# Stack loads issued in two halves, and three TensorE jobs put at other positions of a step

## The chip, the core and the metric

One Trainium2 chip, of which the program uses one core. The time is device microseconds of one launch. The engines that compute are TensorE (PE; its weight loads stand as PEld in the profile), VectorE (DVE), ScalarE (ACT) and GpSimd (POOL); SyncE (SP) issues nearly all transfers.

## The reference, cut to what matters

Two pre-norm transformer layers over x of 32 batches x 256 rows x 128 columns, float32:

```python
x = x + attn0(layernorm(x))         # 16 heads of 8, softmax over 256 keys
x = x + ffn0(layernorm(x))          # 8 experts: hidden 32, the one with the least
                                    # reconstruction loss per batch gives the adapter
x = x + attn1(layernorm(x))         # the same heads with rotary embedding, causal
x = x + ffn1(layernorm(x))          # sigmoid(xr Wr) * (relu(xk Wk)^2 Wv), with the row before
```

The attention is softmax(q k^T / sqrt(8)) v, head by head, then a projection. The feed-forward network of layer 0 computes the reconstruction of each expert and its mean squared loss, takes the expert with the least loss for each batch, and adds that expert's adapter (128 to 64 to 128, with relu) to a base projection.

## The kernel before

A batch of one layer is an *item*; there are 64, and a loop over *steps* g runs them as a pipeline. In step g, item g is in its second scoring, exponential and weighing ("b" scores, probabilities, output); item g+2 is in its first scoring ("a" scores, for the row maxima); item g+3 has its stacks loaded (LOAD); item g+4 is projected to q and k (PROJECT); item g+5 is normalised; item g+1 carries its maxima over (CARRY), and item g-1 is divided, projected out and added to x (DONE). The feed-forward jobs of layer 0 are done for batches 2 to 6 items behind, those of layer 1 for batches 32 items and a few more behind. Steps 0 to 31 are *kind 0* (layer 0 leads), steps 32 to 63 *kind 1*. In the first four steps the losses of the feed-forward network are not there yet; in the last four of kind 0 the projected item is already one of layer 1; the first five of kind 1 have feed-forward jobs of layer 0 left.

A step has 16 *positions* in kind 0 and 12 in kind 1. At each position p PE scores one chunk of a (L1074, two heads into a PSUM bank; causal chunks with a mask, L1071) and one chunk of b (L1097); DVE takes the maxima of the a chunk (L783), ACT the exponential of the b chunk (L593). Two banks alternate for each: chunk c of a waits for the maxima of c-2, chunk c of b for the exponential of c-2. All other jobs are put at positions by the table `AT` (one dictionary for each kind, and one for the steps behind the last item); each engine's `step` goes through the positions and issues what the table puts there, in the order in which its code names the jobs. On PE, at a position, that order is: TX (L1138), the chunk of a, the chunk of b, F_GRAM, LAST_PV, the other weighings, F_TX, QK, F_LOSS (L1299, L1301), TOUT (L1228), TMAX (L1205), V in kind 1, F_UP, TBACK (L1243), M_KR, F_H, M_TX, Y, V in kind 0, M_V, F_DOWN (L1311). On ACT the exponential comes first, then F_HID, OUT, MOVE_MAX (L656) and the rest.

The weighing of an item (`weigh`, L1120) is in four blocks of eight float32 matmuls, 32 output columns wide each, so that four lie beside each other in the array. Block k waits for the probabilities of its last chunk; blocks 0 to 2 stand three positions (`PV_AFTER`) behind that chunk: 6, 10, 14 in kind 0, and 5, 8, 11 in kind 1; block 3 stands at LAST_PV of the next step. Other jobs with few output columns are F_GRAM (32), F_LOSS (1), TMAX (48) and F_DOWN (64). All other matmuls have 128.

The maxima: DVE's maxima of an item are split by POOL into three bfloat16 parts, transposed by PE (TMAX) into bank `m0` in kind 0 and `m1` in kind 1, moved to SBUF by ACT (MOVE_MAX, L656, semaphore `maxT_ready`), and carried by a transfer of SP (`carry_max`, L364 to L366) into rows 72 to 74 of `qstack`; the b scores of the next step wait for it. In kind 0 TOUT uses `m0` too, and so `transpose_out` waits for `maxT_ready` of the step; in kind 1 `transpose_back` (TBACK) does.

The stacks: q and k, split into three bfloat16 parts, are written to a scratch in DRAM (`store_parts`, L397) and read back as stacks of 72 rows (`load_stacks`): for each of the three thirds one DMA into `qstack` (L357) and one into `kstack` (L358), 24 rows of all 16 heads each. All six tell one semaphore, `stacks_loaded`, and the first chunk of a waits for all of them. In SP's order a step is: load_stacks, store_result, carry_max, load_adapter, store_parts, then the loads of x and of late weights in the first steps.

Of the kernel before, what the change touches and what calls it, by code (L numbers as in the profile page):

```python
# [9 lines left out]
NB, T, D = 32, 256, 128  # L10
P = 128
NT = T // P
H, HD = 16, 8
NPART = 3
KROWS = NPART * NPART * HD
MROWS = NPART
PIECE = 4
EPS = 1e-5

# [70 lines left out]
class Signals:  # L90


    def __init__(self, sem, causal):
        self.stats_done, self.meanvar_done, self.vareps_done, self.rstd_done = map(
            sem, ("stats_done", "meanvar_done", "vareps_done", "rstd_done"))
        self.xn_done, self.xnT_in_psum, self.xnT_ready = sem("xn_done"), sem("xnT_in_psum"), sem("xnT_ready")
        self.qk_in_psum = sem("qk_in_psum")
        self.halves_swapped, self.sines_done = (sem("halves_swapped"), sem("sines_done")) if causal else (None, None)
        self.qk_moved = sem("qk_moved")
        self.qk_ready = sem("qk_ready") if causal else self.qk_moved  # L100
        self.part_rounded, self.part_taken, self.parts_ready = (
            sem("part_rounded"), sem("part_taken"), sem("parts_ready"))
        self.parts_stored, self.stacks_loaded = sem("parts_stored"), sem("stacks_loaded")
        self.v_in_psum, self.v_ready = sem("v_in_psum"), sem("v_ready")
        self.a_scored, self.a_maxed = sem("a_scored"), sem("a_maxed")
        self.msplit_step, self.mparts_ready = sem("msplit_step"), sem("mparts_ready")
        self.maxT_in_psum, self.maxT_ready, self.maxrow_loaded = (
            sem("maxT_in_psum"), sem("maxT_ready"), sem("maxrow_loaded"))
        self.b_scored, self.exp_done = sem("b_scored"), sem("exp_done")
        self.probs_ready = sem("probs_ready") if causal else self.exp_done  # L110
        self.pv_done, self.out_moved, self.out_in_psum = sem("pv_done"), sem("out_moved"), sem("out_in_psum")
        self.recip_done, self.normed = sem("recip_done"), sem("normed")
        self.back_in_psum, self.back_moved = sem("back_in_psum"), sem("back_moved")
        self.y_in_psum, self.x_updated = sem("y_in_psum"), sem("x_updated")
        self.x_biased = None if causal else sem("x_biased")


class Layer:


    def __init__(self, index, layers, causal, w, sem):
        self.index, self.layers, self.causal, self.w = index, layers, causal, w
        if causal:
            self.a_chunks = [(0, range(4 * c, 4 * c + 4), P) for c in range(4)]
            self.a_chunks += [(1, range(2 * c, 2 * c + 2), T) for c in range(8)]
        else:
            self.a_chunks = [(qt, range(2 * c, 2 * c + 2), T) for qt in range(NT) for c in range(8)]

        self.b_chunks, self.block_last = [], []
        for region in range(2):  # L130
            for ab in range(2):
                for kt in range(NT):
                    if causal and kt == 1:
                        self.b_chunks.append((region, ab, kt, range(4), P))
                    else:
                        self.b_chunks += [(region, ab, kt, range(2), 0), (region, ab, kt, range(2, 4), 0)]
                self.block_last.append(len(self.b_chunks) - 1)
        self.NA, self.NBC, self.NK = len(self.a_chunks), len(self.b_chunks), len(self.block_last)
        self.block_of = [next(k for k in range(self.NK) if self.block_last[k] >= c) for c in range(self.NBC)]
        self.sig = Signals(lambda nm: sem(f"a{index}_{nm}"), causal)  # L140

    def probs_at(self, n, c):
# [10 lines left out]

AT = (
    dict(F_GRAM=2, TX=1, LAST_PV=2, F_TX=3, QK=4, TMAX=5, F_LOSS=5, TOUT=7, F_UP=8, TBACK=10,
         F_H=11, Y=12, V=13, F_DOWN=15, PV_AFTER=3, M_KR=None, M_TX=None, M_V=None,
         STATS=2, F_MOMENTS=3, CENTRE=4, COSINES=6, ROPE_SUM=7, F_EXPERT=6, DIVIDE=8, F_UPDATE=9,
         F_STATS=10, F_BIAS=12, UPDATE=13, F_CENTRE=14,
         M_MIXED=None, M_GATE=None, M_CENTRE=None, M_STATS=None,
         F_HID=0, MOVE_X=2, OUT=3, F_MOVE_X=4, MOVE_Q=5, MOVE_K=6, SWAP=5, MOVE_MAX=6, ROUND1=7, ROUND2=9, MOVE_BACK=10,  # L160
         F_RELU=13, MOVE_V=14, M_ACT=None, M_SQUARE=None, M_MOVE_X=None,
         SPLIT=0, RSTD=3, BIAS=12, SINES=6, REST1=8, REST2=10, F_RSTD=12, M_RSTD=None, M_DELTA=None),
    dict(TX=0, F_DOWN=1, F_GRAM=1, F_TX=2, M_V=2, LAST_PV=2, QK=3, F_LOSS=3, V=4, TOUT=6, TMAX=7, F_UP=8, M_TX=8,
         TBACK=10, M_KR=9, F_H=10, Y=11, PV_AFTER=3,
         M_STATS=0, STATS=1, F_STATS=1, M_CENTRE=4, F_MOMENTS=2, M_GATE=3, M_MIXED=6, F_EXPERT=4, COSINES=5,
         F_CENTRE=6, DIVIDE=7, ROPE_SUM=8, F_UPDATE=9, CENTRE=9, F_BIAS=11, UPDATE=11,
         M_SQUARE=0, MOVE_X=1, F_HID=2, OUT=3, F_MOVE_X=3, SWAP=4, MOVE_Q=4, MOVE_K=4, MOVE_V=5, MOVE_MAX=8,
         M_MOVE_X=9, ROUND1=9, MOVE_BACK=10, M_ACT=10, ROUND2=11, F_RELU=11,
         REST2=0, M_DELTA=1, F_RSTD=4, SPLIT=3, SINES=5, RSTD=6, M_RSTD=2, REST1=10, BIAS=11),

# [3 lines left out]
                        "F_MOVE_X", "SWAP", "MOVE_Q", "MOVE_K", "MOVE_V", "MOVE_MAX", "ROUND1", "MOVE_BACK", "ROUND2",  # L174
                        "F_RELU", "REST2", "F_RSTD", "SPLIT", "SINES", "RSTD", "REST1", "BIAS")),
         M_STATS=0, M_MIXED=1, M_CENTRE=3, M_GATE=4, M_DELTA=0, M_RSTD=1, M_SQUARE=0, M_ACT=2, M_MOVE_X=4,
         M_KR=1, M_V=2, M_TX=3, PV_AFTER=3),
)


def network(nc, a, out, x_sb, w, mem, column):
# [5 lines left out]
    NLOADS = 2 * NPART  # L187
# [3 lines left out]
    with ctx:  # L191
# [3 lines left out]
        def sem(nm):  # L195
            return ctx.enter_context(nc.semaphore(nm))

        def bank(nm):
            return ctx.enter_context(nc.psum_tensor(nm, [P, 512], F32))

        qstack, kstack, vpad, f_hx, f_hidT, f_up, m_xnT = (
            mem[nm] for nm in ("qstack", "kstack", "vpad", "f_hx", "f_hidT", "f_up", "m_xnT"))
# [81 lines left out]
        apart = sem("apart")  # L284
# [44 lines left out]

        @block.sync  # L330
        def _(sp):
            def stack_rows(n, first):

                ap = scratch[n, first, :, :]
                return bass.AP(ap.tensor, ap.offset, [[H * T, NPART * HD], [1, H * T]])

            def load_stacks(it):
                sig = it.layer.sig

                old = it.before(4)  # L340
                if old:
                    sp.wait_ge(old.layer.sig.b_scored, old.count(old.layer.NBC))
                    sp.sem_inc(apart, 1)
                else:

                    sp.wait_ge(filled, it.place() + 1)
                    sp.sem_inc(apart, 1)
                sp.wait_ge(sig.parts_stored, it.count(32))
                sp.sem_inc(apart, 1)

                last = it.before(1)
                if last:
                    sp.wait_ge(last.layer.sig.stacks_loaded, last.count(16 * NLOADS))
                    sp.sem_inc(apart, 1)
                for third in range(NPART):
                    rows = slice(third * NPART * HD, (third + 1) * NPART * HD)
                    sp.dma_start(qstack[rows, it.n, :], stack_rows(it.n, 0)).then_inc(sig.stacks_loaded, 16)  # L357
                    sp.dma_start(kstack[rows, it.n, :], stack_rows(it.n, NPART + third))\  # L358
                        .then_inc(sig.stacks_loaded, 16)

            def carry_max(it):
                sig = it.layer.sig
# [24 lines left out]
            def store_parts(it):  # L387
                sig = it.layer.sig
                sp.wait_ge(sig.parts_ready, it.count())
                sp.sem_inc(apart, 1)  # L390

                old = it.before(4)
                if old:
                    sp.wait_ge(old.layer.sig.stacks_loaded, old.count(16 * NLOADS))
                    sp.sem_inc(apart, 1)
                for slot, first, count in ((0, 0, 2 * NPART), (2 * NPART, NPART, NPART - 1)):
                    sp.dma_start(scratch[it.n, slot:slot + count, :, :].rearrange("a p t -> p a t"),  # L397
                                 parts[:, first:first + count, :]).then_inc(sig.parts_stored, 16)
# [657 lines left out]
        def _(pe):  # L1056
            def score_a(it, c):
                layer, sig = it.layer, it.layer.sig
                if c == 0:
                    pe.wait_ge(sig.stacks_loaded, it.count(16 * NLOADS))  # L1060
                qt, heads, keys = layer.a_chunks[c]

                last = it.before(1)
                if c >= 2:
# [306 lines left out]
            def step(S):  # L1371
                at = AT[S.table()]
                it, scored, head, done = S.item(0), S.item(SCORE), S.item(PROJECT), S.item(DONE)
                for p in range(positions(S)):
# [7 lines left out]
                        f_gram(S.ffn(-4))  # L1382
                    if p == at["LAST_PV"] and done:
                        weigh(done, done.layer.NK - 1)
                    if it:
                        for k in range(it.layer.NK - 1):
                            if p == it.layer.block_last[k] + at["PV_AFTER"]:
                                weigh(it, k)
                    if p == at["F_TX"] and S.ffn(-3):
                        f_transpose_x(S.ffn(-3), S)  # L1390
                    if p == at["QK"] and head:
# [167 lines left out]
```

## Time and profile before

| what | us |
|---|---|
| time, median of 3 runs | 1184.78 (1184.27 to 1194.33) |
| the profiled execution | 1181.86 |
| its span (first to last instruction) | 1180.2 |
| TensorE busy | 1130.0 |
| VectorE busy | 952.5 |
| ScalarE busy | 815.2 |
| GpSimd busy | 588.1 |

A row of the timeline is a start in us from the start of the span, a length in us, engine, line, operation, what is written from what, and in brackets how long the engine was idle before it and what ended that. Matmuls overlap: the next one starts before the modelled end of the one before, so start to start is what a job costs on PE, not its length.

### The profile page before, as it was taken

Reading aid. Unit: us, or ns where it says so; the run is one execution under the profiler, and the core shown is the slowest. Engines: PE = TensorE matmul, PEld = TensorE weight load, DVE = VectorE, ACT = ScalarE, POOL = GpSimd, SP = SyncE. Lnnn points to the kernel's source line nnn. Section 1 sums busy time; section 2 is a strip of 40 time slices with the busy share of each in tenths; the row PEclk is TensorE's granted clock in tenths of the full one; section 3 lists DMA queues with packets and bytes.
Section 4 is the critical chain, followed back from the end, with each engine's and each line's share of the span. In section 5 each row is a group of like instructions: output and inputs, shape, how many; then the busy total and the mean of one; then the engine's idle time right before and its main releaser. Section 6 shows DMA issues by size and latency. Waiting matters only on the chain. (4 is left out here: it accounts for less than half of the span.)

```text
span 1180.2 us, 37303 instructions
## 1 busy us (share of the span) xinstructions
PE 1130.0 (96%) x13132; PEld 809.1 (69%) x13132; DVE 952.5 (81%) x2399; ACT 815.2 (69%) x1793; POOL 588.1 (50%) x1131
## 2 busy tenths in 40 slices
PE   3999999999999999999999998999999999999995
PEld 2466677677777777777666676777777777777664
DVE  4878888888888888888886777889889998888753
ACT  2278767777777777767766666777777777777672
POOL 4433233232333323233232666777777777777662
PEclk9999999999999999999999999999999999999998
DMA  5865443434434343443424234445454555454400
GB/s 148 215 154 143 101 109 87 114 84 104 101 86 117 89 103 94 94 108 83 115 69 115 71 97 94 111 116 122 119 122 117 128 128 124 112 126 118 98 17 18
DMA packets 113707, 126.06 MB, mean 107 GB/s; under 512 B 15697, under 2 KB 103922, under 8 KB 104306
## 3 DMA queue, kind: packets, MB, share of 16 engines
q1 hardware_dynamic: 113090, 123.41, 43.2%
q8 instruction: 105, 1.72, 0.7%
q14 instruction: 80, 0.66, 0.2%
q10 hardware_dynamic: 432, 0.27, 0.1%
HBM read 84.32 MB, written 37.75 MB: 103 GB/s over the span
## 5 line engine op out<-in xcount | busy, mean ns | idle before, releaser
L593 ACT ACTIVATE probs<-b 128x512 f32<-128x512 f32 x896 | 530.0, 597 | 279.3 <-PE b L1097 275.1
L783 DVE TENSOR_REDUCE negmax<-a 128x2 f32<-128x512 f32 (+1 forms) x896 | 600.8, 682 | 126.4 <-PE a L1074 118.3
L1074 PE MATMUL a<-kstack,qstack 72*128 72x256 bf16 (+1 forms) x2048 | 353.5, 265 | 12.9 <-DMA kstack<-parts_scratch 9.3
L1097 PE MATMUL b<-qstack,kstack 75*128 75x256 bf16 (+1 forms) x2048 | 344.4, 259 | 2.2 <-ACT probs L593 1.8
L1074 PEld LDWEIGHTS a<-kstack,qstack 72*128 72x128 bf16 x2048 | 174.2, 99 | 123.2 <-DVE negmax L783 49.2
L1120 PE MATMUL o<-probs,vpad 128*32 128x256 f32 (+1 forms) x4096 | 246.7, 358 | 2.1 <-POOL probs L461 2.1
L461 POOL TENSOR_SCALAR_AFFINE_SELECT probs<-probs 128x256 f32<-128x256 f32 (+1 forms) x384 | 184.4, 489 | 80.9 <-ACT probs L593 77.8
L1097 PEld LDWEIGHTS b<-qstack,kstack 75*128 75x128 bf16 x2048 | 182.2, 97 | 27.4 <-ACT probs L593 5.3
L472 POOL TENSOR_TENSOR resid<-qk,parts 128x512 f32<-128x512 f32 x64 | 76.1, 1189 | 187.8 <-ACT parts L642 187.7
L1120 PEld LDWEIGHTS o<-probs,vpad 128*32 128x32 f32 x4096 | 109.3, 109 | 81.0 <-issue 16.2
L1071 PE MATMUL a<-mask,ident_bf 128*128 128x256 bf16 (+1 forms) x384 | 119.4, 311 | 2.2 <-DMA kstack<-parts_scratch 2.2
L478 POOL TENSOR_TENSOR parts<-resid,parts 128x512 bf16<-128x512 f32 x64 | 74.0, 1156 | 32.4 <-ACT parts L647 32.4
L487 POOL CAST mparts<-negmax 128x32 bf16<-128x32 f32 x64 | 13.4, 209 | 99.1 <-DVE negmax L783 99.1
L1071 PEld LDWEIGHTS a<-mask,ident_bf 128*128 128x128 bf16 x384 | 37.4, 97 | 25.7 <-issue 8.5
L502 POOL TENSOR_SCALAR vareps<-meanvar 128x2 f32<-128x2 f32 x64 | 18.0, 282 | 73.4 <-DVE meanvar L799 73.4
L525 POOL TENSOR_TENSOR roped<-roped,w_late 128x512 f32<-128x512 f32 x32 | 34.8, 1089 | 36.6 <-ACT roped L635 36.6
L506 POOL TENSOR_TENSOR rstd<-vareps,w_first 128x2 f32<-128x2 f32 x64 | 46.0, 720 | 11.7 <-POOL vareps L502 7.5
L868 DVE TENSOR_TENSOR x_sb<-m,x_sb 128x256 f32<-128x256 f32 x64 | 26.9, 420 | 29.5 <-PE m L1250 29.5
L642 ACT ACTIVATE parts<-qk 128x512 bf16<-128x512 f32 x64 | 40.0, 626 | 14.1 <-DVE qk L844 13.8
L647 ACT ACTIVATE parts<-resid 128x512 bf16<-128x512 f32 x64 | 41.1, 642 | 9.0 <-POOL resid L472 9.0
L821 DVE TENSOR_SCALAR xn<-x_sb,meanvar,rstd 128x128 f32<-128x128 f32 x128 | 38.9, 346 | 6.5 <-POOL rstd L506 6.5
L1288 PE MATMUL mt<-f_hx 128*32 128x32 f32 (+1 forms) x2048 | 42.9, 236 | 0.0
(137 smaller groups left out, 1684.5 us busy)
## 6 DMA issues: line engine op xcount, KB each, us to landing
qstack<-parts_scratch SPq DMA_DIRECT2D x192, 192.0 KB
kstack<-parts_scratch SPq DMA_DIRECT2D x192, 192.0 KB
parts_scratch<-parts SPq DMA_DIRECT2D x64, 384.0 KB, 2.6
parts_scratch<-parts SPq DMA_DIRECT2D x64, 128.0 KB, 2.5
out_dram<-x_sb SPq DMA_DIRECT2D x32, 128.0 KB, 7.0
x_sb<-in_x_dram SPq DMA_DIRECT2D x7, 512.0 KB, 4.2
qstack<-maxT SPq DMA_DIRECT2D x64, 24.0 KB
w_late<-in_w_late_dram SPq DMA_DIRECT2D x2, 672.5 KB, 5.7
```

The lines of the kernel that those rows point to most:

```text
L461: nc.gpsimd.affine_select(out=tile, in_=tile, compare_op=ALU.is_ge, fill=0.0, base=0, pattern=[[0, n], [1, P]], channel_multiplier=-1)\
L472: nc.gpsimd.tensor_tensor(resid[:, :, :], qk[:, :, :], parts[:, 0::NPART, :], ALU.subtract).then_inc(sig.part_taken, 1)
L478: nc.gpsimd.tensor_tensor(parts[:, 2::NPART, :], resid[:, :, :], parts[:, 1::NPART, :], ALU.subtract).then_inc(sig.parts_ready, 1)
L506: nc.gpsimd.tensor_tensor(inverse[:, n, :], spread[:, n, :], w["neghalf"][:, 0:NT], ALU.pow)\
L593: nc.scalar.activation(probs[:, layer.probs_at(it.n, c), :], bank_b[c % 2][:, :], ACT.Exp)\
L647: nc.scalar.activation(parts[:, 1::NPART, :], resid[:, :, :], ACT.Copy).then_inc(sig.part_rounded, 1)
L783: nc.vector.tensor_reduce(out=negmax[:, it.n % 2, qt, heads[0]:heads[-1] + 1], in_=bank_a[c % 2][:, :].rearrange("p (h k) -> p h k", k=key ...
L1071: nc.tensor.matmul(masked, w["ident_bf"][:, :], w["mask"][:, 0:len(heads), :], start=True, stop=False, skip_group_check=True)
L1074: mm = nc.tensor.matmul(ps[:, i * keys:(i + 1) * keys], qstack[0:KROWS, it.n, h * T + qt * P:h * T + qt * P + P], kstack[0:KROWS, it.n, h ...
L1097: mm = nc.tensor.matmul(bank_b[c % 2][:, i * nq:(i + 1) * nq], kstack[0:KROWS + MROWS, it.n, h * T + kt * P:h * T + kt * P + P], qstack[0: ...
L1120: mm = nc.tensor.matmul(bank_o[32 * j:32 * j + 32, region * T + q0:(region + 1) * T], vpad[:, it.n % 2, kt, h * 32:(h + 1) * 32], probs[:, ...
L1288: mm = nc.tensor.matmul(mt[e * HE:(e + 1) * HE, g * GW + lo:g * GW + lo + width], f_hx[:, n, t, own:own + HE], f_hx[:, n, t, at:at + width ...
```

## The change

- Each of the six stack DMAs becomes two, one for heads 0 to 7 and one for heads 8 to 15; the six lower ones are issued first. Two semaphores take the place of one. The first chunk of a waits for the lower half alone, the first chunk with head 8 for the upper half. What waited for all loads (the next load_stacks and store_parts) waits for both semaphores.
- `PV_AFTER` goes; `weighed_at` names the positions of blocks 0 to 2: in kind 0 5, 10, 14 (5 was 6), in kind 1 5, 8, 11 as before.
- In kind 0, F_DOWN goes from position 15 to 14.
- In kind 1, TMAX goes from 7 to 8 and MOVE_MAX from 8 to 9. In kind 0 both stay (5 and 6), and so does TOUT (7).

```diff
+HALF = H * T // 2
...
+        self.stacks_loaded = [sem("lower_stacks_loaded"), sem("upper_stacks_loaded")]
...
+        self.weighed_at = {5: 0, 8: 1, 11: 2} if causal else {5: 0, 10: 1, 14: 2}
...
-         F_H=11, Y=12, V=13, F_DOWN=15, PV_AFTER=3, M_KR=None, M_TX=None, M_V=None,
+         F_H=11, Y=12, V=13, F_DOWN=14, M_KR=None, M_TX=None, M_V=None,
...
-    dict(TX=0, F_DOWN=1, F_GRAM=1, F_TX=2, M_V=2, LAST_PV=2, QK=3, F_LOSS=3, V=4, TOUT=6, TMAX=7, F_UP=8, M_TX=8,
-         TBACK=10, M_KR=9, F_H=10, Y=11, PV_AFTER=3,
+    dict(TX=0, F_DOWN=1, F_GRAM=1, F_TX=2, M_V=2, LAST_PV=2, QK=3, F_LOSS=3, V=4, TOUT=6, TMAX=8, F_UP=8, M_TX=8,
+         TBACK=10, M_KR=9, F_H=10, Y=11,
...
-         M_SQUARE=0, MOVE_X=1, F_HID=2, OUT=3, F_MOVE_X=3, SWAP=4, MOVE_Q=4, MOVE_K=4, MOVE_V=5, MOVE_MAX=8,
+         M_SQUARE=0, MOVE_X=1, F_HID=2, OUT=3, F_MOVE_X=3, SWAP=4, MOVE_Q=4, MOVE_K=4, MOVE_V=5, MOVE_MAX=9,
...
                 last = it.before(1)
                 if last:
-                    sp.wait_ge(last.layer.sig.stacks_loaded, last.count(16 * NLOADS))
-                    sp.sem_inc(apart, 1)
-                for third in range(NPART):
-                    rows = slice(third * NPART * HD, (third + 1) * NPART * HD)
-                    sp.dma_start(qstack[rows, it.n, :], stack_rows(it.n, 0)).then_inc(sig.stacks_loaded, 16)
-                    sp.dma_start(kstack[rows, it.n, :], stack_rows(it.n, NPART + third))\
-                        .then_inc(sig.stacks_loaded, 16)
+                    for loaded in last.layer.sig.stacks_loaded:
+                        sp.wait_ge(loaded, last.count(16 * NLOADS))
+                        sp.sem_inc(apart, 1)
+                for half in range(2):
+                    heads = slice(half * HALF, (half + 1) * HALF)
+                    for third in range(NPART):
+                        rows = slice(third * NPART * HD, (third + 1) * NPART * HD)
+                        sp.dma_start(qstack[rows, it.n, heads], stack_rows(it.n, 0, half))\
+                            .then_inc(sig.stacks_loaded[half], 16)
+                        sp.dma_start(kstack[rows, it.n, heads], stack_rows(it.n, NPART + third, half))\
+                            .then_inc(sig.stacks_loaded[half], 16)
...
-                if c == 0:
-                    pe.wait_ge(sig.stacks_loaded, it.count(16 * NLOADS))
                 qt, heads, keys = layer.a_chunks[c]
+                if qt == 0 and heads[0] % (H // 2) == 0:
+                    pe.wait_ge(sig.stacks_loaded[heads[0] // (H // 2)], it.count(16 * NLOADS))
...
-                    if it:
-                        for k in range(it.layer.NK - 1):
-                            if p == it.layer.block_last[k] + at["PV_AFTER"]:
-                                weigh(it, k)
+                    if it and p in it.layer.weighed_at:
+                        weigh(it, it.layer.weighed_at[p])
```

## Rows read from the trace of the kernel before

**Rows 1.** The page's first part: busy time, share of the span, instructions of PE.

```profile
PE 1130.0 (96%) x13132; PEld 809.1 (69%) x13132; DVE 952.5 (81%) x2399; ACT 815.2 (69%) x1793; POOL 588.1 (50%) x1131
```

**Rows 2.** The timeline of PE, positions 5 to 7 of a layer-0 step (start, length).

```profile
420.39 0.38 PE L1097 MATMUL b<-qstack,kstack 75*128 75x256 bf16 x2
420.70 0.24 PE L1299 MATMUL mt<-neg_expert,f_rowloss 128*1 128x8 f32 x4
...
420.93 0.29 PE L1205 MATMUL m<-ident_bf,mparts 128*48 128x128 bf16 x2
...
421.38 0.38 PE L1097 MATMUL b<-qstack,kstack 75*128 75x256 bf16 x2
421.70 1.07 PE L1120 MATMUL o<-probs,vpad 128*32 128x256 f32 x16
422.70 0.39 PE L1074 MATMUL a<-kstack,qstack 72*128 72x256 bf16 x2
422.93 0.38 PE L1097 MATMUL b<-qstack,kstack 75*128 75x256 bf16 x2
423.15 0.60 PE L1228 MATMUL m<-w_first,outT 128*128 128x128 f32 x4
```

**Rows 3.** The timeline of ACT in the same step, position 6.

```profile
421.80 0.60 ACT L593 ACTIVATE probs<-b 128x512 f32<-128x512 f32 x1
422.30 0.36 ACT L656 ACTIVATE maxT<-m 48x256 bf16<-48x256 bf16 x1
```

**Rows 4.** The timeline of all engines, step 29, one of layer 0's last four.

```profile
591.99 0.36 ACT L656 ACTIVATE maxT<-m 48x256 bf16<-48x256 bf16 x1
...
592.50 0.63 PE L1228 MATMUL m<-w_first,outT 128*128 128x128 f32 x4 [0.35 <-ACT maxT L656]
```

**Rows 5.** The timeline of PE: position 15, and positions 0 and 2 behind it.

```profile
431.79 0.39 PE L1074 MATMUL a<-kstack,qstack 72*128 72x256 bf16 x2
...
432.91 0.39 PE L1074 MATMUL a<-kstack,qstack 72*128 72x256 bf16 x2
...
434.15 0.39 PE L1074 MATMUL a<-kstack,qstack 72*128 72x256 bf16 x2
```

**Rows 6.** The timeline of DVE over the same positions: maxima of 15, of 0 to 2.

```profile
432.22 0.69 DVE L783 TENSOR_REDUCE negmax<-a 128x2 f32<-128x512 f32 x1
433.41 1.89 DVE L783 TENSOR_REDUCE negmax<-a 128x2 f32<-128x512 f32 x3 [0.50 <-PE a L1074]
```

**Rows 7.** The timelines of DVE (maxima of 5 and 6, of 7) and PE (`a` of 10).

```profile
420.83 1.45 DVE L783 TENSOR_REDUCE negmax<-a 128x2 f32<-128x512 f32 x2
...
423.13 0.69 DVE L783 TENSOR_REDUCE negmax<-a 128x2 f32<-128x512 f32 x1
...
425.36 0.38 PE L1074 MATMUL a<-kstack,qstack 72*128 72x256 bf16 x2
```

**Rows 8.** The timeline of all engines in a layer-1 step, positions 9 to 11.

```profile
877.45 0.60 ACT L593 ACTIVATE probs<-b 128x512 f32<-128x512 f32 x1 [0.85 <-PE b L1097]
...
878.22 0.68 DVE L783 TENSOR_REDUCE negmax<-a 128x2 f32<-128x512 f32 x1
...
878.71 0.38 PE L1243 MATMUL m<-w_first,weighed 128*128 128x128 f32 x2
...
878.96 0.28 PE L1071 MATMUL a<-mask,ident_bf 128*128 128x256 bf16 x1
```

**Rows 9.** SP's waits (us, times, longest), and the timeline around the first score.

```profile
SPq L364 <- ACT maxT L656: 299.9, 63, 10.8
...
18.47 0.32 SPq L357 DMA_DIRECT2D qstack<-parts_scratch  x1
...
27.54 0.61 PE L1074 MATMUL a<-kstack,qstack 72*128 72x256 bf16 x2 [9.35 <-DMA kstack<-parts_scratch]
```

**Rows 10.** The page's DMA issues (KB, us to landing); PE's timeline at layer 1's position 0.

```profile
parts_scratch<-parts SPq DMA_DIRECT2D x64, 384.0 KB, 2.6
...
881.61 0.38 PE L1097 MATMUL b<-qstack,kstack 75*128 75x256 bf16 x2
```

More of the change, by code:

```diff
@@ L102, in __init__ @@
             sem("part_rounded"), sem("part_taken"), sem("parts_ready"))
-        self.parts_stored, self.stacks_loaded = sem("parts_stored"), sem("stacks_loaded")
+        self.parts_stored = sem("parts_stored")
+        self.stacks_loaded = [sem("lower_stacks_loaded"), sem("upper_stacks_loaded")]
         self.v_in_psum, self.v_ready = sem("v_in_psum"), sem("v_ready")
@@ L176 @@
          M_STATS=0, M_MIXED=1, M_CENTRE=3, M_GATE=4, M_DELTA=0, M_RSTD=1, M_SQUARE=0, M_ACT=2, M_MOVE_X=4,
-         M_KR=1, M_V=2, M_TX=3, PV_AFTER=3),
+         M_KR=1, M_V=2, M_TX=3),
 )
@@ L331, in _, with stack_rows @@
         def _(sp):
-            def stack_rows(n, first):
+            def stack_rows(n, first, half):
                 ap = scratch[n, first, :, :]
-                return bass.AP(ap.tensor, ap.offset, [[H * T, NPART * HD], [1, H * T]])
+                return bass.AP(ap.tensor, ap.offset + half * HALF, [[H * T, NPART * HD], [1, HALF]])
             def load_stacks(it):
@@ L393, in store_parts @@
                 if old:
-                    sp.wait_ge(old.layer.sig.stacks_loaded, old.count(16 * NLOADS))
-                    sp.sem_inc(apart, 1)
+                    for loaded in old.layer.sig.stacks_loaded:
+                        sp.wait_ge(loaded, old.count(16 * NLOADS))
+                        sp.sem_inc(apart, 1)
                 for slot, first, count in ((0, 0, 2 * NPART), (2 * NPART, NPART, NPART - 1)):
```

## The prediction

> **What bounds the kernel now.** I read the page's first part, then the timeline of one repeated step, engine by engine. The page puts TensorE (PE) at 96% of the span [rows 1]: a job taken off it pays, and a wait put in front of it costs, unless something else binds at that place. So I looked for the places inside a step where PE does wait, and for those where it nearly does.
>
> The reader is to see three things. First, around positions 5 to 8 of a layer-0 step PE's starts follow each other without a hole [rows 2]. Second, ScalarE (ACT) moves the transposed maxima (L656) right behind the exponential of position 6 [rows 3], and the transposition of the attention output (L1228, TOUT) waits for exactly that move, because both use the PSUM bank `m0`. In the step shown the move ends at 422.30 + 0.36 = 422.66 and L1228 starts at 423.15: some 0.3 us to spare after the hand-over. In one of the last four layer-0 steps, where other ACT jobs stand before that exponential, the spare is gone and PE stands still: L656 ends at 591.99 + 0.36 = 592.35, L1228 starts at 592.50 and its row names the wait [rows 4]. So this hand-over costs 0.15 us. Third, the step's other tight place is position 2: its score `a` at 434.15 starts 0.05 after the first maximum of a group of three ends on VectorE (DVE), 433.41 + 0.69 = 434.10 [rows 5, 6].
>
> **The change, part by part.**
>
> *Block 0 of the weighing goes from position 6 to 5 of layer 0.* In PE's order it now stands behind `b` of position 5 and ahead of the losses (L1299) and the maxima's transposition (L1205, TMAX), and all three stand ahead of `a` and `b` of position 6. Before, `b` to the losses took 420.70 - 420.39 = 0.31, the losses 0.23, L1205 to `b` of position 6 0.45, and the weighing 422.70 - 421.70 = 1.00 [rows 2]. After, the weighing starts at 420.70. The losses are tiny matmuls of a tile as narrow as the weighing's; no row shows them right behind one, so what they add there is bounded by 0 (they run while the weighing ends) and 0.23. I take 0, as their output and weights depend on nothing in the weighing. Then L1205 starts at 421.70 instead of 420.93, and `b` of position 6 at 422.15 instead of 421.38.
>
> What is late next: ACT's exponential of position 6 starts 0.42 behind its `b` (421.38 to 421.80), L656 starts 0.50 behind that and takes 0.36 [rows 2, 3]. After: 422.57, 423.07, end 423.43. MOVE_MAX and TOUT keep positions 6 and 7 in layer 0's table. PE, rid of the weighing at position 6, is ready for TOUT at 422.15 + 0.22 + 0.45 = 422.82; it gets it at 423.43 + 0.15 = 423.58, against 423.15 before. So position 7 ends 0.43 later, though PE has less to do. Behind the waiting L1228 are queued all later jobs of PE, and DVE and ACT wait for those; positions 8 to 14 keep their spacing.
>
> *F_DOWN (L1311) goes from position 15 to 14.* Behind a `b`, a narrow tile starts 0.31 later, a full-width job 0.22 (422.93 to 423.15): the move saves one such entry, 0.09. But `a` of position 15 then stands behind it, 0.45 before `a` of position 0 (432.91) as in 422.70 to 423.15: at 432.91 + 0.43 - 0.09 - 0.45 = 432.80. Its maximum follows 0.43 behind (431.79 to 432.22), at 433.23, the next 0.60 later, and ends at 434.52; `a` of position 2 at 434.57, late by 0.42 [rows 5, 6]. Without the move it would be late by 0.43. Price 0, bounds -0.09 and +0.1.
>
> *TMAX of layer 1 goes from 7 to 8, its move on ACT from 8 to 9.* PE saves an entry of 0.09 ahead of position 9. But `a` of position 11 (878.96) starts 0.06 after a DVE maximum ends (878.22 + 0.68 = 878.90) [rows 8], and DVE's work does not move; the gain turns into waiting. The moved L656 would follow the exponential of position 9: 877.45 + 0.50 = 877.95, end 878.31, with the hand-over 878.46; the transposition back (L1243), which waits for it, stands at 878.71 [rows 8]. Spare 0.25: price 0, bounds -0.09 and +0.1 for each of 27 steps without feed-forward jobs.
>
> *The stack loads in two halves.* Twelve DMA issues on SP instead of six, with the same bytes. At 0.32 us each the six more take 2 us of SP's step; its wait for L656 is 299.9 us over 63 steps, 4.8 each [rows 9]: hidden there. If that cover went, 2 us of issues would delay the maxima's row. That row, in layer 1 issued behind L656 (now about 878.4), must land before `b` of position 0 at 881.61, 3.2 us later; the nearest landing on the page is 2.6 us [rows 10]. Price 0, with little spare. The added semaphore waits are for transfers long landed. The gain is where the loads are waited for: the first score starts at 27.54 after a wait of 9.35, the first issue being at 18.47 [rows 9]. If half of these 9.1 us goes, the score comes 4.5 earlier; if 2.6 of landing is fixed, 3.2; and the upper half, landing near 27.5 as before, is asked for four chunks later. I take 3.0, bounds 0 and 4.5; PE binds behind it, so it should survive.
>
> *Sum.* Layer 0 has 24 steps with all of this: 24 x 0.43 = 10.3. The three steps before them, without losses, have the same order of jobs (1.2 together, bounds 0 and 2). The four last wait for L656 already; what remains is a later start of the maxima of position 6: 0.8, bounds 0 and 1.8. The start: -3.0. Together +9.3 on the profiled execution's 1181.9 (span 1180.2): 1191.2. That execution is 2.9 below the median of the three runs; against the median it is 1194.1.
>
> **A rule weighed.** A narrow tile starts 0.31 behind a `b`, a full-width job 0.22 [rows 2]; the merged jobs lose such entries. The Trainium skill says in TensorEngine Tiling, Key Properties, that a change of tiling mode drains the engine. By that rule, with nothing else binding, fewer changes are a gain throughout; that is the second rival below, worked out from rows.
>
> **The rivals.** *L1228 does not wait, but DVE binds.* For it: the spare of 0.3 us. Against: the sum above uses it up. PE then reaches position 7 earlier by 0.33 (2.31 from 420.39 to 422.70 becomes 0.31 + 1.00 + 0.45 + 0.22). DVE's two maxima end at 420.83 + 1.45 = 422.28 and the next starts 0.85 later [rows 7]. After, the maximum of position 6 begins 0.43 behind its `a`, at 422.36, and ends at 423.05; the next two begin at 423.90 and 424.50, and `a` of position 10 may start at 424.50 + 0.69 + 0.06 = 425.25 against 425.36: about 0.1 a step is left. 1184.8 - 2.4 - 3.0 = 1179.4.
>
> *Every merged job pays in full*, faster where I say slower: 24 x (0.33 + 0.09) = 10.1, 27 x 0.09 = 2.4 and 3.0 at the start: 1169.3. It decides if L656 is done by 422.67, so that L1228 follows at 422.82, and if DVE is ready. Against it stand the maxima that PE waits for at positions 2 and 11.
>
> *Slower still.* The losses wait for the weighing's end: 0.23 more on 24 steps, 5.5: 1199.6. Or the maxima's row of layer 1 lands late, say by 0.3, on 27 steps, 8.1: 1202.2.
>
> *The split gives nothing at the start*: 1197.1. The Trainium skill says in DMA: Bandwidth & Descriptors, Rules for kernel authors, that two transfers to disjoint partition halves are not worth it, since they share the same DMA engines. By it the whole lands no sooner; here the halves are columns, and the first score needs only one.
>
> **How the numbers follow.** The forecast 0.50, its own range 1189 to 1199 (bounds of the small terms); DVE binding 0.12; all merges paying 0.11; slower still 0.20; nothing at the start 0.07. The predicted time is the forecast's, 1194. Eight in ten need the cases from 1179 to nearly the slowest: 1174 to 1203. One per cent (11.8 us, about what a measurement of this kernel can tell from no change) puts the borders at 1173 and 1196.6. Faster: the merges, and a little of DVE binding, 0.12. Slower: the slower case 0.20, the upper quarter of the forecast 0.12, half of the last rival 0.03: 0.35. Within: 0.53.
>
> **What would show it.** In the profile after: steady layer-0 steps 0.43 longer; L1228 with an idle time before it that names L656; L656 behind a later exponential; layer-1 steps of the same length, `a` of position 11 still behind DVE; the first score near 24.5 with a DMA wait near 6. I am wrong if L1228 follows `b` of position 7 without a hole, if layer-1 steps change by more than 0.1, or if PE waits for the maxima's row at position 0.

## The result and the profile after

| what | before | after |
|---|---|---|
| time, median (us) | 1185.69 (1181.98 to 1194.33, 6 runs) | 1200.07 (1196.85 to 1201.33, 6 runs) |
| ratio to before, 95% interval | | 1.0105 (1.0072 to 1.0139) |
| the profiled execution (us) | 1181.86 | 1200.58 |
| its span (us) | 1180.2 | 1198.5 |

The changed kernel is slower by about 1.05%. In its listing the lines of PE, ACT and DVE stand ten further down: the weighing is L1130 (was L1120), the losses L1309 and L1311, TMAX L1215, TOUT L1238, MOVE_MAX L666, the score `a` L1084 and its mask L1081, `b` L1107, the maxima L793, F_DOWN L1321.

The page's first part, to be read beside [rows 1]: PE works as long as before, DVE and ACT a little less. The time did not come from work.

```profile
PE 1130.1 (94%) x13094; PEld 816.4 (68%) x13132; DVE 947.2 (79%) x2399; ACT 809.5 (68%) x1793; POOL 588.6 (49%) x1131
```

PE's waits name what it came from: TOUT (L1238) waits for the maxima's move (L666) on 31 of the 32 layer-0 steps (step 0 has no TOUT), 18.3 us in all (0.7 us on two before). Columns: who waits for whom, us in total, times, longest.

```profile
PE m L1238 <- ACT maxT L666: 18.3, 31, 0.6
...
PE a L1084 <- DMA kstack<-parts_scratch: 6.1, 2, 5.7
...
PE b L1107 <- DMA qstack<-maxT: 1.4, 4, 0.6
```

The timeline of PE, positions 5 to 7 of the same layer-0 step as [rows 2]:

```profile
428.93 0.38 PE L1107 MATMUL b<-qstack,kstack 75*128 75x256 bf16 x2
429.24 1.07 PE L1130 MATMUL o<-probs,vpad 128*32 128x256 f32 x16
430.13 0.25 PE L1309 MATMUL mt<-neg_expert,f_rowloss 128*1 128x8 f32 x4
430.23 0.19 PE L1311 MATMUL mt<-twice_bd2T,f_xsum 128*1 128x8 f32 x2
430.36 0.29 PE L1215 MATMUL m<-ident_bf,mparts 128*48 128x128 bf16 x2
430.58 0.39 PE L1084 MATMUL a<-kstack,qstack 72*128 72x256 bf16 x2
430.81 0.38 PE L1107 MATMUL b<-qstack,kstack 75*128 75x256 bf16 x2
431.03 0.38 PE L1084 MATMUL a<-kstack,qstack 72*128 72x256 bf16 x2
431.25 0.38 PE L1107 MATMUL b<-qstack,kstack 75*128 75x256 bf16 x2
432.23 0.63 PE L1238 MATMUL m<-w_first,outT 128*128 128x128 f32 x4 [0.60 <-ACT maxT L666]
```

And ACT there, beside [rows 3]:

```profile
431.23 0.60 ACT L603 ACTIVATE probs<-b 128x512 f32<-128x512 f32 x1 [0.92 <-PE b L1107]
431.72 0.36 ACT L666 ACTIVATE maxT<-m 48x256 bf16<-48x256 bf16 x1
```

The chain is plain: weighing, losses, TMAX, `b` of position 6 (430.81), its exponential (431.23), the maxima's move (431.72 to 432.08), and 0.15 later TOUT (432.23). The last `b` ahead of it started 0.98 earlier, where a full-width job follows a `b` after 0.22 [rows 2]: PE loses 0.76 there. From TOUT to the TOUT of the next step it is 432.23 to 451.43, 19.20, against 423.15 to 441.79, 18.64, in the kernel before: +0.56.

At the start, beside [rows 9], the first score, the first chunk with the upper half, and the first exponential (54.60 before):

```profile
23.96 0.61 PE L1084 MATMUL a<-kstack,qstack 72*128 72x256 bf16 x2 [5.65 <-DMA kstack<-parts_scratch]
...
27.26 0.61 PE L1084 MATMUL a<-kstack,qstack 72*128 72x256 bf16 x2 [0.45 <-DMA kstack<-parts_scratch]
...
51.55 0.60 ACT L603 ACTIVATE probs<-b 128x512 f32<-128x512 f32 x1 [1.81 <-PE b L1107]
```

Where the profiled executions part, from the first exponential of a step to that of the next:

| stretch | after minus before (us) |
|---|---|
| start to the first exponential | -3.05 |
| steps 0 to 3 | +0.85, +0.66, +0.67, +0.50 |
| step 4 | +0.48 |
| steps 5 to 27 | +0.56 each, 12.9 |
| steps 28 to 31 | +0.27, +0.23, +0.31, +0.26 |
| all up to the first layer-1 step (step 32) | +14.0 |
| step 36 | +2.9 |
| the other layer-1 steps and the end | +1.4 |

The profiled executions are 18.3 apart (spans), the medians 14.4; the profiled execution of the kernel before is 3.8 below its median. The last two rows are small against the one above them, but not simple. A repeated layer-1 step takes 15.66 instead of 15.59. Step 36 is taken up under the hardware, below. Near the end PE of the kernel before waited 2.18 us for stack loads in one step, at 1116.30; the kernel after does not, and it has four short waits for the maxima's row instead (1.4 us, above).

### The profile page after: what moved, and what is told of

It reads as the page before. It is cut to its first block and busy times, and to the rows that moved or that the text cites. A ratio compares the mean times of both kernels' runs of the same rounds, so it can differ in the third digit from the quotient of the medians.

```text
span 1198.5 us, 37836 instructions
## 1 busy us (share of the span) xinstructions
PE 1130.1 (94%) x13094; PEld 816.4 (68%) x13132; DVE 947.2 (79%) x2399; ACT 809.5 (68%) x1793; POOL 588.6 (49%) x1131
## 5 line engine op out<-in xcount | busy, mean ns | idle before, releaser
L793 DVE TENSOR_REDUCE negmax<-a 128x2 f32<-128x512 f32 (+1 forms) x896 | 596.8, 681 | 147.9 <-PE a L1084 143.7
L1084 PE MATMUL a<-kstack,qstack 72*128 72x256 bf16 (+1 forms) x2048 | 353.7, 265 | 12.9 <-DMA kstack<-parts_scratch 6.1
L1107 PE MATMUL b<-qstack,kstack 75*128 75x256 bf16 (+1 forms) x2048 | 344.8, 260 | 4.3 <-ACT probs L603 2.5
L1130 PE MATMUL o<-probs,vpad 128*32 128x256 f32 (+1 forms) x4096 | 246.7, 359 | 2.2 <-POOL probs L471 2.2
L1084 PEld LDWEIGHTS a<-kstack,qstack 72*128 72x128 bf16 x2048 | 176.5, 99 | 103.1 <-DVE negmax L793 26.1
L1107 PEld LDWEIGHTS b<-qstack,kstack 75*128 75x128 bf16 x2048 | 182.3, 97 | 30.5 <-ACT probs L603 6.4
L482 POOL TENSOR_TENSOR resid<-qk,parts 128x512 f32<-128x512 f32 x64 | 76.1, 1189 | 204.7 <-ACT parts L652 204.7
L1130 PEld LDWEIGHTS o<-probs,vpad 128*32 128x32 f32 x4096 | 109.3, 109 | 81.2 <-issue 16.1
L1081 PE MATMUL a<-mask,ident_bf 128*128 128x256 bf16 (+1 forms) x346 | 105.0, 303 | 1.5 <-DVE negmax L793 0.2
L497 POOL CAST mparts<-negmax 128x32 bf16<-128x32 f32 x64 | 13.4, 209 | 113.9 <-DVE negmax L793 113.9
L1081 PEld LDWEIGHTS a<-mask,ident_bf 128*128 128x128 bf16 x384 | 37.5, 98 | 25.7 <-issue 14.5
L1260 PE MATMUL m<-l_wo_heads,weighedT 128*128 128x128 f32 x256 | 42.9, 291 | 0.5 <-ACT weighedT L684 0.5
```

Source lines behind the costliest of these rows:

```text
L482: nc.gpsimd.tensor_tensor(resid[:, :, :], qk[:, :, :], parts[:, 0::NPART, :], ALU.subtract).then_inc(sig.part_taken, 1)
L793: nc.vector.tensor_reduce(out=negmax[:, it.n % 2, qt, heads[0]:heads[-1] + 1], in_=bank_a[c % 2][:, :].rearrange("p (h k) -> p h k", k=key ...
L1081: nc.tensor.matmul(masked, w["ident_bf"][:, :], w["mask"][:, 0:len(heads), :], start=True, stop=False, skip_group_check=True)
L1084: mm = nc.tensor.matmul(ps[:, i * keys:(i + 1) * keys], qstack[0:KROWS, it.n, h * T + qt * P:h * T + qt * P + P], kstack[0:KROWS, it.n, h ...
L1107: mm = nc.tensor.matmul(bank_b[c % 2][:, i * nq:(i + 1) * nq], kstack[0:KROWS + MROWS, it.n, h * T + kt * P:h * T + kt * P + P], qstack[0: ...
L1130: mm = nc.tensor.matmul(bank_o[32 * j:32 * j + 32, region * T + q0:(region + 1) * T], vpad[:, it.n % 2, kt, h * 32:(h + 1) * 32], probs[:, ...
```

## The experiments

Theory: the weighing put ahead of the losses and TMAX pushes the maxima's move behind a later exponential, and TOUT waits for that move. Rivals: the twice as many stack DMAs, the moves of F_DOWN and TMAX, or the merged jobs themselves cost the time. The fifth and sixth experiments ask for the two sizes that the forecast had not: 0.13 more a layer-0 step, and 0.07 a layer-1 step. The length of a step is taken from one TOUT (layer 0) or one TBACK (layer 1) to the next in a repeated step.

### Block 0 of the weighing back at position 6

```diff
-        self.weighed_at = {5: 0, 8: 1, 11: 2} if causal else {5: 0, 10: 1, 14: 2}
+        self.weighed_at = {5: 0, 8: 1, 11: 2} if causal else {6: 0, 10: 1, 14: 2}
```

> The changed kernel with block 0 of the weighing put back to position 6 of layer 0; the split loads and the moves of F_DOWN, TMAX and MOVE_MAX stay. Theory (the weighing ahead of the losses and TMAX pushes MOVE_MAX back, and TOUT waits for it): the steady layer-0 step goes from 19.20 back to 18.64, PE's wait of TOUT for the maxima's move (31 times, 18.3 us in all) goes, the first exponential stays near 51.6, layer-1 steps stay at 15.66; the time comes to about 1183, 1 to 4 below the kernel before. Rival (the twice as many stack DMAs slow the steps of layer 0, or F_DOWN's move does): the layer-0 step stays near 19.1 and the time near 1197.

Measured: 1183.77 us, ratio to the kernel before 0.9983 (0.9965 to 1.0001). Layer-0 step 18.62 (419.50 to 438.12), the wait of TOUT for the move back to 0.7 us on two steps, as in the kernel before, first exponential at 50.94, layer-1 step 15.67. All else that the change does was still in this kernel: block 0's place alone makes the loss.

### The split loads alone

The kernel before with the loads, semaphores and waits of the change, and none of the moved jobs.

> The kernel before with the split loads alone; no job of PE or ACT is moved. Theory: the first exponential comes 3.05 earlier than in the kernel before (51.55), layer-0 steps 18.64 as before; layer-1 steps 15.66, if the 0.07 that they lost comes from the added wait for the upper half. Rival: layer-1 steps 15.59, as in the kernel before, if the 0.07 comes from TMAX and MOVE_MAX one position later. Time 1182 to 1185 by both; if the whole loss came from the loads, 1195 or more.

Measured: 1182.07 us, ratio 0.9976 (0.9953 to 0.9999). First exponential at 51.62, layer-0 step 18.64, layer-1 step 15.67. So the split loads bring the start's 3 us and cost the 0.07 a layer-1 step. Beside the kernel above, which differs by the moves of F_DOWN (layer 0) and of TMAX and MOVE_MAX (layer 1) only, those moves are worth 0.02 a layer-0 step (18.64 to 18.62) and nothing in layer 1 (15.67 both).

### Block 0 alone

```diff
-                            if p == it.layer.block_last[k] + at["PV_AFTER"]:
+                            if p == it.layer.block_last[k] + at["PV_AFTER"] - (k == 0 and not it.layer.causal):
```

in the kernel before, and nothing else.

> The kernel before with block 0 of layer 0's weighing at position 5 alone; loads in one piece, all other jobs in their old places. Theory: the steady layer-0 step is 19.20 as in the changed kernel, the first exponential at 54.6 and layer-1 steps at 15.59 as in the kernel before; time 16 to 18 above the kernel before. Rival (the loss needs the split loads or the other moves beside it): a step nearer to 18.64 and less than 8 above.

Measured: 1203.14 us, ratio 1.0133 (1.0095 to 1.0170); layer-0 step 19.21, first exponential 55.06, layer-1 step 15.59. The wait stands in PE's list as in the changed kernel (in the numbering of the kernel before):

```profile
PE m L1228 <- ACT maxT L656: 18.3, 31, 0.6
```

One part done alone gives the loss, one part undone takes it away. The rivals that put it on the loads or on the other moves fall.

### The maxima's move ahead of the exponential

In layer 0 MOVE_MAX goes from 6 to 5, and in ACT's code its line goes behind the moves of q and k, so that it is the last job of position 5.

```diff
-         F_HID=0, MOVE_X=2, OUT=3, F_MOVE_X=4, MOVE_Q=5, MOVE_K=6, SWAP=5, MOVE_MAX=6, ROUND1=7, ROUND2=9, MOVE_BACK=10,
+         F_HID=0, MOVE_X=2, OUT=3, F_MOVE_X=4, MOVE_Q=5, MOVE_K=6, SWAP=5, MOVE_MAX=5, ROUND1=7, ROUND2=9, MOVE_BACK=10,
...
-                    if p == at["MOVE_MAX"] and S.item(CARRY):
-                        move_max(S.item(CARRY), max_bank(S))
...
+                    if p == at["MOVE_MAX"] and S.item(CARRY):
+                        move_max(S.item(CARRY), max_bank(S))
                     if p == at["ROUND1"] and head:
```

> The changed kernel with the maxima's move on ACT in layer 0 at position 5, behind the move of q and so ahead of the exponential of position 6; the weighing stays at 5. Theory: the move no longer stands behind an exponential that the merged jobs push back, so TOUT does not wait; PE reaches position 8 about 0.2 earlier than in the kernel before, and VectorE takes that back at the chunks that wait for its maxima: the steady layer-0 step is 18.45 to 18.64, the time 1179 to 1185. Rival: the loss comes from the merged jobs themselves (the losses and TMAX right behind the weighing), and the step stays at 19.0 or more, the time above 1194.

Measured: 1180.19 us, ratio to the kernel before 0.9965 (0.9944 to 0.9985); layer-0 step 18.41, just under the 18.45 to 18.64 expected. The timeline of PE and ACT in a layer-0 step of this kernel, with the TOUT of the step behind it:

```profile
418.49 0.29 PE L1215 MATMUL m<-ident_bf,mparts 128*48 128x128 bf16 x2
...
419.39 0.38 PE L1107 MATMUL b<-qstack,kstack 75*128 75x256 bf16 x2
419.61 0.60 PE L1238 MATMUL m<-w_first,outT 128*128 128x128 f32 x4
...
438.02 0.60 PE L1238 MATMUL m<-w_first,outT 128*128 128x128 f32 x4
...
418.88 0.38 ACT L666 ACTIVATE maxT<-m 48x256 bf16<-48x256 bf16 x1 [0.44 <-PE m L1215]
419.36 0.60 ACT L603 ACTIVATE probs<-b 128x512 f32<-128x512 f32 x1
```

ACT waits 0.44 for TMAX, in a hole that it had anyway (0.92 ahead of that exponential in the changed kernel), the move ends at 419.26, and TOUT follows `b` after 0.22 with no wait. The weighing is still at position 5, so it was not the merged jobs that lost the time, but the exponential ahead of the move. And the merge itself is worth something once nothing waits for it: 18.41 against 18.62 with the weighing at 6, 0.21 a step. PE shows no idle time over most of such a step (start and end of the stretch, its length, PE busy and records, granted clock, DMA share, GB/s):

```profile
417.00:435.00 18.00, 18.00 (x236) 1.00 0.34 91
```

That does not say that PE waits for nothing. Matmuls overlap, and a short wait hides behind the modelled end of the matmul before it. At positions 1 and 2 `a` still follows DVE:

```profile
411.30 0.38 PE L1148 MATMUL m<-w_first,xn 128*128 128x128 f32 x2
411.59 0.39 PE L1084 MATMUL a<-kstack,qstack 72*128 72x256 bf16 x2
411.82 0.38 PE L1107 MATMUL b<-qstack,kstack 75*128 75x256 bf16 x2
412.19 0.39 PE L1084 MATMUL a<-kstack,qstack 72*128 72x256 bf16 x2
...
410.84 2.48 DVE L793 TENSOR_REDUCE negmax<-a 128x2 f32<-128x512 f32 x4 [0.55 <-PE a L1084]
```

The first of these four maxima ends at 410.84 + 0.69 = 411.53, the second 0.60 later at 412.13, and an `a` starts 0.06 behind each. What the merge saves at positions 5 to 7 is not lost there, for the step is 0.21 shorter.

In layer 0's last four steps the move at 5 does not help. From one first exponential to the next they are 0.23 to 0.30 longer than before, as in the changed kernel. TOUT's wait for the move is gone there, and PE waits for DVE instead. DVE starts its maximum of position 6 late, behind the early weighing, and has the rotary jobs of a layer-1 item to do as well. In step 29, the wait and that maximum:

```profile
590.33 0.39 PE L1084 MATMUL a<-kstack,qstack 72*128 72x256 bf16 x2 [0.59 <-DVE negmax L793]
...
586.46 0.69 DVE L793 TENSOR_REDUCE negmax<-a 128x2 f32<-128x512 f32 x1 [0.96 <-PE a L1084]
```

### The losses one position later

```diff
-    dict(F_GRAM=2, TX=1, LAST_PV=2, F_TX=3, QK=4, TMAX=5, F_LOSS=5, TOUT=7, F_UP=8, TBACK=10,
+    dict(F_GRAM=2, TX=1, LAST_PV=2, F_TX=3, QK=4, TMAX=5, F_LOSS=6, TOUT=7, F_UP=8, TBACK=10,
```

> The changed kernel with the losses (F_LOSS) at position 6 of layer 0 instead of 5, so that TMAX follows the weighing directly. Theory (the losses do not run while the weighing ends; weighing, losses and TMAX are 0.89 + 0.23 from start to start, and weighing and TMAX alone 1.00): TMAX, the maxima's move and TOUT come 0.12 earlier and the losses lie in TOUT's wait: the steady layer-0 step is 19.08 instead of 19.20. Rival (the losses cost nothing where they stand, and the 0.13 beyond the forecast comes from elsewhere): 19.20. The time moves by 3 at most.

Measured: 1195.65 us in its one run; layer-0 step 19.08 (430.07 to 449.15), as the theory had it. The time is 4.4 below the median of the changed kernel, where 3 at most was expected; step 36, taken up under the hardware, is 2.8 shorter in this trace. PE there:

```profile
427.19 1.07 PE L1130 MATMUL o<-probs,vpad 128*32 128x256 f32 x16
428.19 0.29 PE L1215 MATMUL m<-ident_bf,mparts 128*48 128x128 bf16 x2
...
430.07 0.63 PE L1238 MATMUL m<-w_first,outT 128*128 128x128 f32 x4 [0.27 <-ACT maxT L666]
```

Weighing to TMAX is 1.00 without the losses between, and 429.24 to 430.36 = 1.12 with them (timeline of the kernel after, above): 0.89 for the weighing with a job of one column behind it, and 0.23 for the losses. So the losses do not run in the weighing's shadow; they save 0.11 of its 1.00 and cost their own 0.23. The net 0.12 is what the step gets back here.

### A second satisfied wait, and the wait one chunk earlier

The changed kernel with one more wait where layer 1 already waits for the upper half:

```diff
+                    if layer.causal and heads[0]:
+                        pe.wait_ge(sig.stacks_loaded[0], it.count(16 * NLOADS))
```

> The changed kernel with one more wait in layer 1, right behind the wait for the upper half of the stacks: for the lower half, which the first chunk has long waited for. Theory (the 0.07 that layer-1 steps lost is what a satisfied wait costs on PE at the chunk that follows VectorE's maximum directly): the steady layer-1 step goes from 15.66 to about 15.73. Rival (the 0.07 comes from the twice as many transfers): 15.66 stays.

Measured: 1198.82 us in its one run, layer-1 step 15.67 (864.86 to 880.53), where the theory had 15.73: no change, so the price is not one for each wait. What it is shows in the records of PE's queue. The kernel after has these for the two lines on which `a` waits for the maxima (L1075 for those of the same item, L1077 for those of the item before):

```profile
L1075 PEldq EVENT_SEMAPHORE  x64: 51/51/51, 26.8 to 1134.7; - x64
...
L1077 PEldq EVENT_SEMAPHORE  x63: 51/51/51, 36.9 to 1132.2; - x63
```

The first group has one record for each of the 64 items: the chunk that waits for the upper half and for the maxima. In the kernel before, that line has no record at all. So with a second wait beside it the wait for the maxima becomes an instruction of its own, 51 ns long, behind DVE's end; a third wait makes no second record (the kernel with three has 64 as well). In the next kernel layer 1 waits for the upper half one chunk earlier, at chunk 1, where the wait for the maxima is for an older chunk; it also has the move at 5.

```diff
-                if qt == 0 and heads[0] % (H // 2) == 0:
-                    pe.wait_ge(sig.stacks_loaded[heads[0] // (H // 2)], it.count(16 * NLOADS))
+                if c == 0:
+                    pe.wait_ge(sig.stacks_loaded[0], it.count(16 * NLOADS))
+                if c == (1 if layer.causal else 4):
+                    pe.wait_ge(sig.stacks_loaded[1], it.count(16 * NLOADS))
```

> The kernel with the maxima's move at position 5, and with the wait for the upper half asked one chunk earlier in layer 1, where PE does not follow VectorE directly (chunk 1 instead of 2). Theory (the wait itself is the cost): layer-1 steady step 15.59 instead of 15.66, layer-0 step 18.42; time about 1.6 below the kernel with the move at 5 alone, 1177 to 1180, and 5 to 8 below the kernel before. Rival (the transfers are the cost): 15.66, no difference to the move at 5 alone.

Measured: 1181.57 us on a chip on which the kernel before took 1187.97, ratio 0.9957 (0.9941 to 0.9974): faster than both kernels of the case, and within its interval the same as the move at 5 alone. The time is 6.4 below the kernel before, as expected (5 to 8), but above the 1177 to 1180 named. Layer-1 step 15.59 (859.14 to 874.73), with all the transfers still there, so the rival that puts the 0.07 on them falls. The records went where the wait went: 32 fewer at chunks of layer 1 behind their own maxima, 32 more (95 instead of 63) at chunk 1:

```profile
L1077 PEldq EVENT_SEMAPHORE  x32: 51/51/51, 26.5 to 580.8; - x32
...
L1079 PEldq EVENT_SEMAPHORE  x95: 51/51/51, 36.8 to 1110.9; - x95
```

The end of the first maximum of a group on DVE and the start of `a` of chunk 2, first in the kernel after:

```profile
883.97 0.69 DVE L793 TENSOR_REDUCE negmax<-a 128x4 f32<-128x512 f32 x1 [0.30 <-PE a L1084]
...
884.81 0.38 PE L1081 MATMUL a<-mask,ident_bf 128*128 128x512 bf16 x1
```

and in this one:

```profile
862.32 0.69 DVE L793 TENSOR_REDUCE negmax<-a 128x4 f32<-128x512 f32 x1 [0.30 <-PE a L1086]
...
863.07 0.39 PE L1083 MATMUL a<-mask,ident_bf 128*128 128x512 bf16 x1
```

884.81 is 0.15 behind the end at 884.66; 863.07 is 0.06 behind 863.01, as in [rows 8] for another chunk. That hand-over is 0.09 longer with the wait beside it, and a whole step 0.07.

### Halves for the first item alone

The move at 5, with halves and the second wait for the first item only; every later item's stacks come in one piece.

```diff
-                for half in range(2):
-                    heads = slice(half * HALF, (half + 1) * HALF)
+                for half in range(2 if it.place() == 0 else 1):
+                    wide = HALF if it.place() == 0 else 2 * HALF
+                    heads = slice(half * HALF, half * HALF + wide)
```

> The kernel with the maxima's move at position 5, where only the first item's stacks are loaded in two halves; all later items are loaded in one piece with one wait. Theory: the start keeps its gain (first exponential near 51.7), layer-1 steps are 15.59 as in the kernel before, layer-0 steps 18.42; the time is 1177 to 1180. Rival (the gain at the start needs the later items' halves too, as they follow each other in the first steps): the first exponential is back near 54.6, the time 1180 to 1183.

Measured: 1184.83 us on the chip of the kernel above (before: 1187.97), ratio 0.9979 (0.9962 to 0.9995). The start kept its gain (51.99), layer-0 step 18.42, layer-1 step 15.59, as expected; the rival falls. But the time missed 1177 to 1180: the kernel is 3 us slower than the one with halves throughout, whose traced steps are the same. PE's waits show part of it: with halves throughout 6.1 us in two waits for the stacks, both at the start; here

```profile
PE a L1085 <- DMA kstack<-parts_scratch: 9.9, 5, 5.7
```

with one of 2.40 at 1114.08, in the step in which the kernel before waited 2.18 and the one with block 0 alone 2.01. None of the seven traces with halves throughout has a wait for the stacks behind the first item. Of 3.8 us more, 2.4 lie there, 0.57 at 800.55 and 0.87 at 37.94, ahead of the first exponential. So the halves of later items seem to have a use that the forecast did not see: towards the end of layer 1, where a whole load lands late, half of it is there in time. The two profiled executions are only 1.4 apart; the rest of the 3 us was not traced.

## Why the prediction was right, and where its sizes were off

The direction, the mechanism and its place were as forecast. The measured 1200.07 lies inside 1174 to 1203, but above the forecast's own range (1189 to 1199) and beyond its border of one per cent (1196.6), to which it gave 0.35. The rise between the medians is 14.4, against 9.3 in the sum; the interval of the ratio, 8.5 to 16.5, holds both. That the terms were too small shows in the trace, term by term:

| term of the forecast | forecast (us) | measured (us) |
|---|---|---|
| layer-0 step, 24 of them | +0.43 each, 10.3 | +0.56 (23) and +0.48 (one), 13.4 |
| the three steps before them | +1.2 | +0.66, +0.67, +0.50, together 1.8 |
| step 0 | not in the sum | +0.85 |
| layer 0's last four | +0.8 | +1.1 |
| F_DOWN | 0 (-0.09 to +0.1 a step) | -0.02 a step |
| TMAX and MOVE_MAX of layer 1 | 0 | 0 |
| start | -3.0 | -3.05 |
| split loads elsewhere | 0 | +0.07 a layer-1 step, and a wait of 2.2 less near the end |
| step 36 | not in the sum | +2.9, not put down to the change |

- **TOUT waits for the move.** Shown: L1238 names L666 on 31 steps; undone, the wait and the loss go, and the hand-over is 0.15, as taken from [rows 4]. The 0.34 of spare that the forecast's rows give was right too: without losses `b` of position 6 comes 1.00 later by these rows, and TOUT 0.65 later in step 2 of the trace.
- **The losses behind the weighing: the term that was too small.** The forecast took 0 between bounds of 0 and 0.23. They cost 0.12 net, in the middle, and the layer-0 step grew by as much more: 0.43 + 0.12 = 0.55 of the 0.56. With 0.12 in its place the 24 steps come to 13.2.
- **The first steps.** The forecast gave the three of them the losses' saving although it said that they have no losses. By its own rows the delay there is 1.00 instead of 0.77, and the price 1.00 - 0.34 = 0.66 a step; measured +0.66 and +0.67 in steps 1 and 2, and +0.50 in step 3, which was not followed up. Step 0 has no TOUT and was not in the sum; part of its +0.85 is not block 0's, since it also grew by 0.2 to 0.4 in the two kernels without the early weighing.
- **Layer 0's last four.** The forecast's reason, a later start of the maxima of position 6, was right, and its 0.8 came out as 1.1. DVE binds there, as the kernel with the move at 5 shows (above).
- **F_DOWN, TMAX of layer 1.** Nothing, as forecast, and for the reason given. With F_DOWN at 14, `a` of position 1 starts 0.29 behind TX and `a` of position 2 0.37 behind `b` (411.30 to 411.59, 411.82 to 412.19, above), for 0.22 and 0.35 in the kernel before: the 0.09 saved is waited for there. With TMAX at 8, `a` of position 11 still starts 0.06 behind DVE (881.05, the maximum ending at 880.31 + 0.68 = 880.99); TMAX's move was not tried by itself. "Layer-1 steps of the same length" did not hold: +0.07, below the 0.1 that was named as a sign of error, and from the wait, which the forecast had put at nothing because its transfer had long landed. The landing was not the price: the wait for the maxima, no longer free, was.
- **The start.** The score came at 23.96 instead of the 24.5 forecast, with a wait of 5.65 for "near 6". Of the 3.58 won there 3.05 arrive at the first exponential; the upper half is waited for 0.45 at 27.26. The Trainium skill says in DMA: Bandwidth & Descriptors, Rules for kernel authors, that two transfers to disjoint partition halves share the same DMA engines and are not worth it. The trace agrees in that the whole is there hardly sooner (27.26 against 27.54 [rows 9]); the halves here are of columns, and the first reader gains 3.58.
- **The rivals.** "Slower still" named the losses, and its 1199.6 is next to the measured 1200.07. Its mechanism occurred at half its price, 0.12 for 0.23; that the number fits all the same is luck: the rest comes from elsewhere, from step 0 and step 36 among others. DVE did not take the gain where its rival had it: with the wait taken away the step is 18.41, 0.23 below the kernel before, where that rival had 0.1. Nor do the merges pay 0.33 at this place: less the losses' 0.12 it is 0.21, which is what the kernel with the move at 5 has over the one with block 0 at 6. The Trainium skill says in TensorEngine Tiling, Key Properties, that a change of tiling mode drains the engine. The trace agrees in that the order with fewer changes of width is 0.21 a step shorter once nothing waits behind it; a drain itself no run here shows. In the changed kernel the wait of 0.76 outweighs the saving.
- **The maxima's row late at position 0.** It was named as a sign of error. It occurs, 1.4 us in four of the layer-1 steps and not in 27, so it decides nothing.

## What to carry to other kernels

Before a job is moved ahead of others on the busiest engine, follow each job that now starts later through the other engines back to this one: here a move on ACT behind a later exponential held up PE by more than the shorter order saved. The remedy was in the order of the other engine, not of PE, and it helped only in the steps where no third engine was waited for next. Of an added wait ask not only when it is satisfied, but what the instruction that carries it is released by: at a chunk that follows another engine's end without slack a second wait cost 0.07 a step, one chunk earlier nothing.

## What the hardware showed that was not expected

**The granted clock fell in one layer-1 step of some executions.** Step 36 took 22.37 us in the profiled execution after, 19.48 before. PE's windows there, with its granted clock, after:

```profile
748.00:750.00 2.00, 1.69 (x15) 1.00 0.32 72
750.00:752.00 2.00, 0.85 (x2) 0.62 0.00 0
752.00:756.00 4.00, 4.00 (x23) 0.50 0.02 6
756.00:758.00 2.00, 2.00 (x22) 0.68 0.00 0
758.00:760.00 2.00, 1.89 (x21) 1.00 0.28 87
```

and at the same place before:

```profile
735.00:737.00 2.00, 0.55 (x6) 1.00 0.11 31
737.00:741.00 4.00, 4.00 (x43) 1.00 0.00 0
```

0.50 is the lower of the two levels, 1.2 of 2.4 GHz. Ahead of the fall PE stood still for 0.78 and 1.45 us (the second for L1364), but the kernel before has an idle time of 1.46 at the same job and kept its clock. Step 36 took 22.4 to 22.6 with block 0 at 6, with the split alone, with block 0 alone and with the wait twice; and 19.5 to 19.6 with the move at 5, with the wait earlier and with the losses later. With halves for the first item alone it took 20.4 at a granted clock of 1.00; there PE waited 0.85 for a load of the adapter. Each part of the change stands in both groups, so the 2.9 us are not put down to the change. The kernel before has a fall of its own, behind its wait of 2.18 near the end, and its step 61 is 1.2 to 1.6 longer than in the other traces:

```profile
1118.00:1122.00 4.00, 4.00 (x35) 0.57 0.00 0
```

With halves for the first item alone a wait of 2.40 at the same place left the clock at 1.00. What decides between the levels was not found.

**A matmul of one output column is not free behind a narrow one.** The losses behind the weighing cost their 0.23 and shorten the weighing by 0.11 only.

**A wait can become an instruction of its own**, 51 ns on PE's queue, when the matmul that it stood with gets a second one. Why a third adds no record was not tried.
